# The set-up of a graph network's kernel written out straight: earlier row loads, other queues, unrolled turns, small steps moved between units

## The diff under test

- SP issues the attribute rows of unit 0 right behind `adst`, with no wait for tables; the row offsets are constants in the code. `heads_i` and `base_i` go to ACT's queue, at ACT's very start, ahead of the weights.
- The node loads stand in SP's queue behind the load of unit 5, the edge lists behind that of unit 8; ACT issues neither.
- All 54 units are written out on SP, PE and DVE. The loop over further rounds remains behind a branch, for data that need more than one; the table `from_i` is gone.
- POOL no longer fills `ahot`; DVE fills its last 20 columns. POOL's all-reduce of `bound` moves from behind `g_lo` to ahead of `sdis`.
- DVE takes `adst` before `heads`; PE does the transposes of the targets before the products of `heads`; `heads_b` is copied behind the first two `make_hot`, and PE's first unit waits for that copy.
- The small steps move: codes to m = 10 and 11 (from 15 and 16), the first inverse root to 23 (14), and the chain of counts, degrees and tables from 17..26 to 24..33. The same products on PE move with them. `norm` is taken ahead of the normalization instead of behind it.

```diff
-                    sp.dma_start(heads_i[:, :], dst.rearrange("(a r c) -> a r c", a=1, c=SR)[:, :, 0]
...
-                sp.wait_ge(s_const, 7)
+
+                def load_nodes_part(a, b):
+                    sp.dma_start(h[:, a:b, :], x[a * P:b * P, :].rearrange("(c p) f -> p c f", p=P)).then_inc(s_x, 16)
...
+                def load_edges():
...
+                    n = i * AU + k if r is None else (r * TURNS + i) * AU + k
+                    if k == 0 and r is None:
+                        at = max(i * (AU * AQ * AE) - OVER, 0)
+                    elif k == 0:
...
-                with sp.Fori(0, TURNS - 1) as i:
-                    for k in range(AU):
-                        load_unit(0, i, k)
-                rounds = attr_rounds(sp)
-                with sp.Fori(0, rounds) as r:
-                    start = first_turn(sp, r)
-                    with sp.Fori(start, TURNS) as i:
-                        for k in range(AU):
-                            load_unit(r, i, k)
+                for n in range(UNITS_A):
+                    load_unit(None, n // AU, n % AU)
+                    if n == AU - 1:
...
+                            load_nodes_part(b * 12, b * 12 + 12)
+                        sp.wait_ge(s_pad, 1)
+                        sp.dma_start(h[0:TAIL, HI - 1, :], x[(HI - 1) * P:N, :]).then_inc(s_x, 16)
+                    elif n == AU + 2:
+                        load_edges()
+                    elif n == AU + 10:
+                        rounds = attr_rounds(sp)
+                sp.wait_ge(s_const, 4)
...
-                nc.gpsimd.memset(hot[:, :, :], 0.0).then_inc(s_const, 1)
...
+                pool.wait_ge(s_const, 1)
+                nc.gpsimd.memset(at_i[:, 0:1], 0).then_inc(s_const, 1)
                 nc.gpsimd.memset(agg[:, :], 0.0).then_inc(s_const, 1)
-                pool.wait_ge(s_const, 5)
-                nc.gpsimd.memset(at_i[:, 0:1], 0).then_inc(s_const, 1)
-                nc.gpsimd.memset(from_i[:, 1:AROUNDS], 0).then_inc(s_const, 1)
-                nc.gpsimd.memset(from_i[:, 0:1], TURNS - 1).then_inc(s_const, 1)
                 nc.gpsimd.memset(cnt[:, HI:HI + 1], float(E)).then_inc(s_targets, 1)
...
+                pool.wait_ge(s_bound, 3)
+                nc.gpsimd.partition_all_reduce(bound[:, :], bound[:, :], P, bass.bass_isa.ReduceOp.max
+                                               ).then_inc(s_bound, 1)
                 pool.wait_ge(s_dis, 1)
...
-                pool.wait_ge(s_bound, 3)
-                nc.gpsimd.partition_all_reduce(bound[:, :], bound[:, :], P, bass.bass_isa.ReduceOp.max
...
-                dve.wait_ge(s_heads, 16)
-                nc.vector.tensor_copy(heads[:, :], heads_i[:, :]).then_inc(s_heads_f, 1)
                 dve.wait_ge(s_adst, 64)
-                dve.wait_ge(s_const, 8)
                 ch.link(nc.vector.tensor_copy(base_q[:, :], adst[:, :, 0]))
                 for t in range(2):
...
-                dve.wait_ge(s_heads_p, -(-NSR // 512))
-                nc.vector.tensor_copy(heads_b[:, :], heads_p[:, 0:NSR]).then_inc(s_heads_b, 1)
+                dve.wait_ge(s_heads, 16)
+                nc.vector.tensor_copy(heads[:, :], heads_i[:, :]).then_inc(s_heads_f, 1)
...
+                ch.link(nc.vector.memset(hot[:, :, AQ * AC * AW:HOT], 0.0))
                 dve.wait_ge(s_base, 32)
                 make_hot(0, 0, 0)
                 make_hot(0, 0, 1)
-
-                with dve.Fori(0, TA) as i:
-                    for k in range(AU):
-                        unit(i, k)
-
-                dve.wait_ge(s_x, 80)
-                for m in range((TURNS - 1 - TA) * AU - 2):
-                    unit(TA + m // AU, m % AU)
+                dve.wait_ge(s_heads_p, -(-NSR // 512))
+                nc.vector.tensor_copy(heads_b[:, :], heads_p[:, 0:NSR]).then_inc(s_heads_b, 1)
+                dve.wait_ge(s_const, 5)
+
+                for n in range(UNITS_A):
+                    if n + 2 < UNITS_A:
+                        make_hot(0, (n + 2) // AU, (n + 2) % AU)
...
+                    if m == 0:
+                        dve.wait_ge(s_x, 80)
...
-                    elif m == 14:
+                    elif m == 23:
...
-                    elif m == 15:
+                    elif m == 8:
+                        dve.wait_ge(s_w, 32)
+                        nc.vector.tensor_tensor(square[:, :], W1_sb[:, :], W1_sb[:, :], ALU.mult).then_inc(s_square, 1)
...
-                    elif m == 16:
+                    elif m == 11:
...
-                    elif m == 17:
+                    elif m == 24:
...
-                    elif m == 19:
+                    elif m == 26:
...
-                    elif m == 20:
+                    elif m == 27:
...
-                    elif m == 21:
+                    elif m == 28:
...
-                    elif m == 26:
+                    elif m == 33:
...
-                    elif m == 28:
+                    elif m == 25:
...
-                add_unit(0, TC, AU - 2)
-                add_unit(0, TC, AU - 1)
-
-                rounds = attr_rounds(dve)
-                with dve.Fori(0, rounds) as r:
...
+                    elif m == 32:
+                        dve.wait_ge(s_bound, 4)
...
+                with dve.If(rounds > 1):
+                    with dve.Fori(1, rounds) as r:
...
+                with nc.allow_non_contiguous_dma(reason="one element of each row or tile, once"):
+                    act.dma_start(heads_i[:, :], dst.rearrange("(a r c) -> a r c", a=1, c=SR)[:, :, 0]
...
+                    act.dma_start(base_i[:, 1:AT], dst[AE - OVER:E].rearrange("(a t e) -> a t e", a=1, e=AE)[:, :, 0]
...
-                    if b < 4:
-                        load_nodes_part(b * 12, b * 12 + 12)
-                    if b == 3:
-                        act.dma_start(h[0:TAIL, HI - 1, :], x[(HI - 1) * P:N, :]).then_inc(s_x, 16)
...
+                act.wait_ge(s_norm_p, 1)
+                nc.scalar.activation(norm[:, :], norm_p[:, :], ACT.Sqrt).then_inc(s_norm, 1)
...
-                act.wait_ge(s_norm_p, 1)
-                nc.scalar.activation(norm[:, :], norm_p[:, :], ACT.Sqrt).then_inc(s_norm, 1)
...
-                pe.wait_ge(s_heads_f, 1)
-                for a in range(0, NSR, 512):
...
-                sum_turns(0, TB_)
-                for m in range((TB_ - TA) * AU, (TC_ - TA) * AU):
-                    sum_unit(0, TA + m // AU, m % AU)
-                    if m == 18:
+                pe.wait_ge(s_heads_f, 1)
+                for a in range(0, NSR, 512):
+                    part = slice(a, min(a + 512, NSR))
+                    nc.tensor.matmul(heads_p[:, part], ones[:, :], heads[:, part], start=True, stop=True
+                                     ).then_inc(s_heads_p, 1)
+                pe.wait_ge(s_heads_b, 2)
+                for n in range(UNITS_A):
+                    sum_unit(0, n // AU, n % AU)
...
+                    if m == 9:
+                        pe.wait_ge(s_square, 2)
...
+                    elif m == 25:
...
-                    elif m == 20:
+                    elif m == 27:
...
-                    elif m == 22:
+                    elif m == 29:
...
-                    elif m == 25:
-                        pe.wait_ge(s_square, 2)
-                        nc.tensor.matmul(norm_p[:, :], square[:, :], ones_p[:, :], start=True, stop=True
-                                         ).then_inc(s_norm_p, 1)
+                    elif m == 32:
                         pe.wait_ge(s_startT, 16)
...
-                sum_turns(TC_, TURNS - 1)
-
-                rounds = attr_rounds(pe)
-                with pe.Fori(0, rounds) as r:
-                    start = first_turn(pe, r)
-                    with pe.Fori(start, TURNS) as i:
-                        for k in range(AU):
-                            sum_unit(r, i, k)
+
+                with pe.If(rounds > 1):
```

113 lines of the change are left out of this document (53 added, 60 removed).

## The program it belongs to

```python
    edge_index = jnp.stack([src, dst])
    batch0 = jnp.zeros((6250,), jnp.int32)
    h = jnp.maximum(_layernorm(x, axis=-1), 0.0)
    x = x + _L0_gnn_ref(h, edge_index, L0_gnn_W1, L0_gnn_b1, L0_gnn_W2, L0_gnn_b2)
    h = jnp.maximum(_layernorm(x, axis=-1), 0.0)
    x = x + _L1_gnn_ref(h, edge_index, edge_attr_64, L1_gnn_u, batch0, L1_gnn_w1, L1_gnn_b1, L1_gnn_w2, L1_gnn_b2, L1_gnn_w3, L1_gnn_b3)
```

## Where the time went without the edit

| | us |
|---|---|
| median of 3 runs | 1143.97 |
| lowest and highest | 1141.23, 1148.65 |
| the profiled execution, its own time | 1149.32 |
| its span in the profile | 1147.5 |
| granted TensorE clock over the span | 0.963 of full |
| busy: PE | 1054.7 (92%) |
| busy: DVE | 696.2 (61%) |
| busy: ACT | 604.9 (53%) |
| busy: POOL | 416.3 (36%) |
| second block's first instruction (SP) | at 260.03 |

### Profiler output for the unedited kernel

The page is one execution under the profiler, slowest core; times in us unless marked ns, Lnnn a source line. Parts: engine busy times, 40 slices in busy tenths (PEclk is TensorE's granted clock), DMA queues, the critical chain, the costliest instruction groups (busy, mean ns, idle before and its releaser), DMA issues.

```text
span 1147.5 us, 25023 instructions
## 1 busy us (share of the span) xinstructions
PE 1054.7 (92%) x10046; PEld 731.1 (64%) x10047; DVE 696.2 (61%) x1200; ACT 604.9 (53%) x1356; POOL 416.3 (36%) x200
## 2 busy tenths in 40 slices
PE   4968988984897999999999999999999999999994
PEld 2968978984675666766666666555555555555552
DVE  4528665647998999999999996023323233333232
ACT  3949635405886889888888896011111111112211
POOL 4654402523596388779591071000100000000000
PEclk9998989985898999999999999999999999999997
DMA  6997998811555256666665521067777777777700
GB/s 226 315 364 240 308 299 295 279 61 38 176 187 183 93 185 205 206 205 206 205 201 188 168 61 30 1 197 221 220 220 220 221 221 220 220 221 220 221 25 17
DMA packets 208237, 217.69 MB, mean 190 GB/s; under 512 B 6590, under 2 KB 184242, under 8 KB 207995
## 3 DMA queue, kind: packets, MB, share of 16 engines
q1 hardware_dynamic: 189511, 196.09, 53.4%
q0 software_dynamic: 4928, 10.26, 3.0%
q10 hardware_dynamic: 13684, 9.78, 2.7%
HBM read 140.56 MB, written 75.55 MB: 188 GB/s over the span
## 4 chain that ended last, share of the span: by engine, by line
PE 64%; POOL 5%; DVE 3%; ACT 2%; issue 1%; DMA 1%
PE dense_p L1519 40%; PE win_p L1501 9%; PE win_p L1605 4%; POOL ql L1227 4%; PE win_p L1596 2%; PE win_p L1581 2%; PE win_p L1613 2%; DVE st L1366 2%; POOL ql L1232 1%; DVE adj_all L1366 1%; ACT uv L1402 1%; PE lin_p L1574 1%; PE lin_p L1536 1%; PE dense_p L1512 1%; PE code_p L1489 1%
## 5 line engine op out<-in xcount | busy, mean ns | idle before, releaser
L1466 ACT CAST adj_all<-win_p 128x392 f16<-128x392 f32 x784 | 348.1, 497 | 43.9 <-PE win_p L1501 19.0
L1519 PE MATMUL dense_p<-adj_all,g_all 128*128 128x448 f16 x1372 | 364.0, 352 | 0.0
L1501 PEld LDWEIGHTS win_p<-adj_all,st 128*128 128x128 f16 x3136 | 214.3, 101 | 137.5 <-DVE adj_all L1366 20.3
L1519 PE MATMUL dense_p<-adj_all,total 128*128 128x448 f16 x1372 | 277.3, 353 | 0.0
L1501 PE MATMUL win_p<-adj_all,st 128*128 128x98 f16 x3136 | 255.3, 212 | 17.1 <-DVE adj_all L1366 11.8
L1366 DVE TENSOR_TENSOR st<-iota_lo,code 128x2048 f16<-128x2048 f16 x196 | 242.6, 1238 | 12.6 <-ACT code L1387 7.2
L728 PE MATMUL agg_p<-ahot,arows 128*64 128x64 f32 x3240 | 201.8, 228 | 23.1 <-DVE ahot L449 23.0
L1519 PEld LDWEIGHTS dense_p<-adj_all,total 128*128 128x128 f16 x1372 | 132.2, 98 | 132.8 <-issue 26.6
L728 PEld LDWEIGHTS agg_p<-ahot,arows 128*64 128x64 f32 x3240 | 200.5, 144 | 24.5 <-issue 24.2
L1366 DVE TENSOR_TENSOR adj_all<-iota_mv,code 128x1568 f16<-128x1568 f16 x196 | 193.6, 988 | 0.0
L1232 POOL TENSOR_TENSOR ql<-ql,pcode 112x256 f32<-112x256 f32 x12 | 118.5, 9877 | 38.3 <-DMA ql<-ql_d,start_i 38.3
(11 more groups left out here) (186 smaller groups left out, 733.8 us busy)
## 6 DMA issues: line engine op xcount, KB each, us to landing
adj_d<-adj_all SPq DMA_DIRECT2D x12, 5488.0 KB, 19.9
adj_all<-adj_d SPq DMA_DIRECT2D x12, 5488.0 KB, 20.8
arows<-in_edge_attr_dram SPq DMA_DIRECT2D x45, 960.0 KB, 5.8
arows<-in_edge_attr_dram SPq DMA_DIRECT2D x9, 640.0 KB
ql<-h_d SPq DMA_DIRECT2D x14, 224.0 KB, 3.8
h<-in_x_dram ACTq DMA_DIRECT2D x4, 768.0 KB
xt<-in_x_dram SPq DMA_DIRECT2D x13, 224.0 KB, 3.1
out_dram<-xt POOLq DMA_DIRECT2D x13, 224.0 KB, 2.9
```

Source lines behind the costliest of these rows:

```text
L1466: nc.scalar.copy(adj[:, b % 2, :, j * GN + k * WN:j * GN + (k + 1) * WN], win_p[:, n % 4, 0:WP * MV].rearrange("p (h d) -> p h d", d=WN)). ...
L1501: ins = nc.tensor.matmul(win_p[:, n % 4, 0:WP * MV] .rearrange("p (h c t) -> p h c t", c=WP, t=PN)[:, :, c, :], st[:, i % 2, k // UW, pair ...
L1519: ins = nc.tensor.matmul(dense_p[:, half, 0:BN], g[:, c, s, :], adj[:, half, c, :], start=(c == 0 and s == 0), stop=(c == HI - 1 and s == 1))
```

## On the chip

Faster: a run takes 2.4% less time than it did.

| | before | after |
|---|---|---|
| median, us | 1145.66 | 1120.49 |
| lowest and highest | 1141.23, 1148.65 | 1110.70, 1122.25 |
| the profiled execution's own time | 1149.32 | 1122.25 |
| its span | 1147.5 | 1120.4 |
| granted TensorE clock over the span | 0.963 | 0.970 |

The medians are of four runs each, taken side by side; the ratio is 0.9757, 95% interval 0.9722 to 0.9792. The change makes the kernel faster by 25.2 us (27.1 between the two profiled spans), where 33.7 was forecast. The time lies in the stated range, and 10 us above the forecast. So the sign and the mechanism were right, and about a quarter of the gain is missing: of these 8.5 us, 4.8 are the later block start in the profile, 1.8 the second block, and 1.9 the difference between the two profiled executions and the medians.

The account below looks back on a forecast made before the run. The set-up's 54 units at 3.50 us of PE time were the floor, with some 43 us lost in waits; POOL would end the block. Block start 226.3 against 260.03, gain 33.7, from 1143.97 to 1110 us; range 1101 to 1118, to 1126 with A and B.

Parts of the forecast that it names:

- The floor and the units: Set-up backbone: 54 units of 3.50 us on PE, 189 us; plus 0.5 for `norm` and 1.5 for DVE's bursts.
- The start: Start of the set-up: `heads_i` beside saturated rows lands at 19.8, so the first unit starts near 27.5, 2.3 us later.
- The waits for `h`: Set-up units: DVE's 17.6 us wait for `h`, with PE's 13.5 in its shadow, is covered by the new order.
- The loop's pause: Where the loop over rounds begins, at 233.4: the 4.65 us pause and its slow unit go, 7.7 us in all.
- T: The end of unit 35, at m = 23 in the set-up, forecast at 158.6 us.
- ACT and POOL from T: End of the block: add and root, normalization, issues and waits, scaling, last `g_lo` and fetches end at T + 67.4.
- Who is last: End of the block: POOL ends at T + 67.4, 1.2 us after PE and DVE at T + 66.2.
- rival B: PE waits for a small table, `firstT` to `startT`, near m = 32: gain only 22 us, 1122; chance 0.08.
- The second block: The second block's streams are the same, so its change was costed at nothing.
- A: Set-up transfers become the bound, needing 313 GB/s throughout; if only 300 is sustained, gain 22 us, 1122; chance 0.17.
- C: Almost nothing: ACT's five issues at the start take 7.99 us each, first unit near 52, gain 9, 1135; chance 0.04.
- D: Slower: at the start, `heads_i` elements wait for several row packets each; at eight packets 1175 us; chance 0.03.

Follow-up runs that it names:

- e7: The changed kernel, but the rows and ACT's element-wise loads are issued only when `adst` has landed; median 1130.72 us, ratio to before 0.9860.
- e4: The changed kernel, but the node loads and edge lists go back to ACT's stream behind its first four count pieces; median 1138.92 us, ratio to before 0.9935.
- e6: The changed kernel, but the first attribute rows wait again for POOL's tables and the target tables; median 1126.24 us, ratio to before 0.9819.
- e5: The kernel before with its 54 units written out on SP, PE and DVE, nothing else changed; median 1141.75 us, ratio to before 0.9956.
- a0: The changed kernel itself, profiled and timed once more against the kernel before; median 1120.06 us, ratio 0.9767, block start 230.32.
- e1: The changed kernel with POOL's all-reduce of `bound` behind `g_lo` again and DVE's use of it behind its last unit; median 1133.68 us, ratio to before 0.9857.
- e10: The changed kernel with the last store of `h` on SP's queue, `bound` at m = 19, and POOL's fetches between its low-half pieces; median 1114.31 us, ratio to before 0.9701.
- e2: The changed kernel with `bound` computed six units earlier, m = 19 instead of 25; median 1114.53 us, ratio to before 0.9744, block start 234.02.
- e8: The changed kernel with POOL's two fetches of codes and their subtractions placed between its last low-half pieces; median 1117.69 us, ratio to before 0.9735.

## Looking back

### Why the prediction was right, and where it was short

The block start was forecast at 226.3 and came at 231.1. By the steps of the sum:

**The floor and the units: right.** 3.50 us a unit; from the first add (29.71) to that of unit 35 (154.38) 124.7 us, of which 122.5 are units; 2.2 for the `norm` product and DVE's bursts, 2.0 forecast.

**The start: forecast 3.8 us too late.** 27.5 forecast, 23.66 measured. The step that failed is the landing of `heads_i`, where I let "each of 1375 / 16 = 86 elements of an engine" wait for a row packet. The price per element holds (20.2 against 9.5 us in e7), but in the change `heads_i` is there by 13.0, not at 19.8. What sets the start is instead `adst`, held by ACT's loads to 11.2, alone it takes 6.45. The lower bound, 18, assumed `heads_i` alone and left out that PE's product of it now stands behind the transposes. The 31 to 32 that the rule of the Trainium skill (DMA: Bandwidth & Descriptors, "Why a DMA increments its semaphore by 16 and not by 1") would have given, by 11 engines instead of 16, is further off; on how many engines `heads_i` runs no row shows.

**The waits for `h`: right**, a wait of 18 us by e4. But that the early start of the rows "by itself buys nothing" was wrong; it gives a lead, which by e6 is worth 4 us in the units and, as inferred there, pays for `h`.

**The loop's pause: right**, 7.7 forecast, 7.7 between the adds by e5 (the block's 7.55 is in part chance, and the medians have 5.4); unrolled turns by themselves nothing.

**T** was forecast at 158.6 and is 154.4, 4.2 earlier.

**ACT and POOL from T: 4.5 short.** T + 67.4 forecast, T + 71.9 measured. The start of the scaling was put at T + 25.6 and came at T + 31.2: ACT waits 5.14 for `deg`, and 3.04 for the `h_d` issue, and both together had 3.5 with the other issues. `deg` is late because DVE's adds of units 37 and 38 come at 164.17 and 168.91, 5.5 and 4.7 us apart. The scaling was 24.3 instead of 24.4 with the last low half, the fetches 16.5 instead of 17.4; these terms were right.

**POOL's drain: 4.6 missing.** "The next block starts 0.3 later" was read from DVE's end in the kernel before. Behind POOL's last instruction come 5.57 us (row above), 4.6 of them past its end. A row of before showed it, at 250.1, and I hadn't looked at sequencer rows of an engine that wasn't last. -4.2 + 4.5 + 4.6 = +4.9, which is the difference but for rounding. Two of the three errors nearly cancel, so that the block start is off by only 4.8 is luck.

**Who is last: right.** POOL bounds the end (a0; e1 makes it later, e10 takes it away), by 1.4 us in the first profile and 6 in the second. PE and DVE came at T + 75 instead of T + 66.2: a wait of 2.79 for `startT` with a slow unit (5.1 us) behind it, the slow units 37 and 38, and the branch of 3.44 us, 2.5 of them behind the last matmul. PE was waiting for `startT`, which was named as a sign of being wrong; it is rival B in small, and it ends nothing. The other such sign came in small too: `sdis` starts 3.7 us behind `dis`, and e2 shows that this isn't on the path.

**The second block: not quite zero**, 889.3 for 887.5, 1.8 us that belong to no edit; both profiles had the long form.

**Rivals.** A: the transfers moved 375 GB/s with stores among them, above the 313 needed; no row was late at the end. C: ACT's five issues took 0.5 to 3.6 us each, not 8. D: `heads_i` beside rows costs about one packet an element, not several.

The branch that replaces the loop is 3.44 us on PE, where the loop's own is 0.07 in the kernel before; on DVE and SP it is 0.07 and 0.05. A taken branch over the body of a further round is a case of what the Trainium skill describes (Runtime: NRT & Kernel Launch, "Instruction fetch mechanics"), and PE's row would fit; no row shows the fetch, and DVE's and SP's rows don't have it. It cost nothing in the change, as POOL ended later.

Open: what exactly of the element-wise loads holds `adst` (the queue doesn't matter), and why the `h_d` issue varies between 2.4 and 9.0.

### What to carry to other kernels

When a change makes the engine that ended a block faster, the next bound is the end of another engine's stream, and its end is not its last busy row: look for drains, branches and configuration rows of every engine at the barrier, also of those that are early now. A store that is issued by the engine whose next work is on the path can hold it, here for 2.4 to 9.0 us with the transfers full; give it to an engine that only issues (0.37 us). And bulk loads with a known due time go behind enough of the steady stream that the stream's lead pays for them.

### What the runs showed of the hardware

- POOL's drain at the end of the set-up's block: 5.56 to 5.58 us in every kernel. PE's, DVE's and SP's are 0.01 to 0.98.
- The change of POOL's configuration, from its own row to the next instruction that works: 6.7 us at 216.4 and 6.6 at 232.7 in the kernel before, 5.7 and 6.8 in e1_reduce_back (at 211.4 and 224.7). These come out alike with the transfers at a share of 0.86 (at 216.4), 0.16 (at 232.7) and 0.01 or less. In the change there are 11.2 us from the all-reduce's end at 167.3 to `sdis` at 178.52, 10.5 in a0_after and 12.6 in e8, at a share of 1.03 to 1.05. This stretch contains the wait for `dis`, which is written at 174.8; had the change taken the forecast's 6.6, it would have been over at 173.9, and `sdis` would have followed `dis` at once, as in e2. It comes 3.7 later. So it lasts longer there or starts later, and why is open. The Trainium skill (GPSIMD Engine Reference, "2.1 Instruction dispatch") gives about 6 us for the first call of freshly loaded code, which fits the first four alone.
- DVE's register loads from `base_i`, ahead of every add, slow down where `h_d` and `ql_d` are stored; in after, 158 to 170, then 40 to 60 (ns min/median/max):

```profile
L467 DVEq TENSOR_LOAD <-base_i x7: 299/1037/1426, 157.9 to 168.1; - x7
```

```profile
L467 DVEq TENSOR_LOAD <-base_i x18: 298/302/323, 40.9 to 59.7; - x18
```

A unit's adds need three of them, and at 1.0 to 1.4 us they would account for the 5.5 us unit above; no run takes them away. Full transfers alone aren't it: their share was 1.02 from 40 to 60 and 0.99 from 158 to 170.
